# Second attention: a third query buffer, the projection inside the list loop, matmuls grouped by rows

## The edit

Queries get a third buffer, XT2, with room taken from SG; loads of queries wait for half tile x - 3 in place of x - 2 (keys still for x - 2). The projection moves from behind the next scores to behind the lists of head 11. In `scores` the products of two heads (48 rows) come first, then their two masks (128 rows); in `lists` the four matmuls of 128 rows come first, then the two of 48 rows, and the slot of side 1 is opened first.

```diff
@@ -69,7 +69,8 @@
             pass
 
         XT1 = ctx.enter_context(nc.sbuf_tensor("XT1", [P, 4096], F32R))
-        SG = ctx.enter_context(nc.sbuf_tensor("SG", [P, 8192], mybir.dt.bfloat16))
+        SG = ctx.enter_context(nc.sbuf_tensor("SG", [P, 4096], mybir.dt.bfloat16))
+        XT2 = ctx.enter_context(nc.sbuf_tensor("XT2", [P, 2048], F32R))
         AF = ctx.enter_context(nc.sbuf_tensor("AF", [P, 19300], F32))
         with nc.sbuf_tensor("AR", [P, 25600], F32R) as AR:
             pass
@@ -141,7 +142,8 @@
               "k": AR1[:, 4096:5120].rearrange("p (s c k) -> p s c k", s=2, c=DC),
               "v": AR1[:, 5120:6144].rearrange("p (s c k) -> p s c k", s=2, c=DC),
               "o": AR1[:, 6144:10240].rearrange("p (s h k) -> p s h k", s=2, h=4)}
-        qst = XT1.rearrange("p (r h k) -> p r h k", r=2, h=16)
+        qst = [v.rearrange("p (h k) -> p h k", h=16)
+               for v in (XT1[:, 0:2048], XT1[:, 2048:4096], XT2)]
         above = SG[:, 0:1536].rearrange("p (r k) -> p r k", r=3)
         less_big = SG[:, 1536:2048]
         ident_b, big_b, negbig_b = SG[:, 2048:2176], SG[:, 2176:2304], SG[:, 2304:2432]
@@ -961,7 +963,7 @@
 
 
         A1 = names("a1", "raw_qkv", "raw_wo", "wq_hi", "wq_lo", "wk_hi", "wk_lo", "wv_hi", "wv_lo", "wo_hi", "wo_lo",
-                   "tables", "vproj", "v", "vz", "stored0", "stored1", "kst0", "kst1", "qst0", "qst1", "mask", "mask_r",
+                   "tables", "vproj", "v", "vz", "stored0", "stored1", "kst0", "kst1", "qst0", "qst1", "qst2", "mask", "mask_r",
                    "ring_full", "ring_free", "kneg", "above", "tiny", "stat", "nmax", "thr", "acc", "cut", "tau",
                    "flag_ps", "exp", "final", "rinv", "pnorm", "turned", "pt", "pv", "o_hi", "o_lo", "yproj", "yadd")
         R1 = names("r1", "proj", "swap", "cos", "sin", "rot", "hi", "lo")
@@ -1026,9 +1028,11 @@
             for x in range(NB):
                 n, i, hf, W = tile_of(x)
                 b = n // QT
-                if x >= 2:
-                    sp.wait_ge(A1["ring_full"], keys_read(x - 2))
+                if x >= 3:
+                    sp.wait_ge(A1["ring_full"], keys_read(x - 3))
                 if n % QT == 0:
+                    if x >= 2:
+                        sp.wait_ge(A1["ring_full"], keys_read(x - 2))
                     for low in (0, 64):
                         for a, s in enumerate((0, 1, 0)):
                             src = scr[b, 4, s].rearrange("(c h) t -> c h t", c=HD1)
@@ -1038,8 +1042,8 @@
                     for j in range(2):
                         for a, s in enumerate((0, 0, 1)):
                             src = scr[b, 2 * hf + j, s].rearrange("(c h) t -> c h t", c=HD1)
-                            sp.dma_start(f32(qst[low + a * HD1:low + (a + 1) * HD1, x % 2, 8 * j:8 * j + 8]),
-                                         src[:, :, i * P:(i + 1) * P]).then_inc(A1[f"qst{x % 2}"], 16)
+                            sp.dma_start(f32(qst[x % 3][low + a * HD1:low + (a + 1) * HD1, 8 * j:8 * j + 8]),
+                                         src[:, :, i * P:(i + 1) * P]).then_inc(A1[f"qst{x % 3}"], 16)
 
         def pe_attn1(pe):
             for r in range(NI):
@@ -1071,30 +1075,32 @@
                 n, i, hf, W = tile_of(x)
                 if q == 0:
                     pe.wait_ge(A1[f"kst{hf}"], 96 * (n // QT + 1))
-                    pe.wait_ge(A1[f"qst{x % 2}"], 16 * 12 * (x // 2 + 1))
-                for h in range(4 * q, 4 * q + 4):
-                    dst = slot(scored(x, h))
-                    nc.tensor.matmul(dst[:, 0:W], qst[0:48, x % 2, h, :], kst[0:48, 4 * hf + h // G1, 0:W],
-                                     start=True, stop=False)
-                    nc.tensor.matmul(dst[:, W - P:W], ident_r, mask_r, start=False, stop=True)\
-                        .then_inc(A1["ring_full"], 1)
+                    pe.wait_ge(A1[f"qst{x % 3}"], 16 * 12 * (x // 3 + 1))
+                for pair in range(2 * q, 2 * q + 2):
+                    two = (2 * pair, 2 * pair + 1)
+                    for h in two:
+                        nc.tensor.matmul(slot(scored(x, h))[:, 0:W], qst[x % 3][0:48, h, :],
+                                         kst[0:48, 4 * hf + h // G1, 0:W], start=True, stop=False)
+                    for h in two:
+                        nc.tensor.matmul(slot(scored(x, h))[:, W - P:W], ident_r, mask_r, start=False, stop=True)\
+                            .then_inc(A1["ring_full"], 1)
 
             def lists(x, h):
 
                 n, i, hf, W = tile_of(x)
-                q, k = qst[:, x % 2, h, :], kst[:, 4 * hf + h // G1, 0:W]
+                q, k = qst[x % 3][:, h, :], kst[:, 4 * hf + h // G1, 0:W]
                 mark = above[:, h % 3, 0:W]
-                pe.wait_ge(A1["above"], 16 * before(x) + h + 1)
-                dst = slot(listed(x, h, 0))
-                nc.tensor.matmul(dst[:, 0:W], negbig_b, mark, start=True, stop=False)
-                nc.tensor.matmul(dst[:, W - P:W], ident_r, mask_r, start=False, stop=False)
-                nc.tensor.matmul(dst[:, 0:W], q[0:48], k[0:48], start=False, stop=True).then_inc(A1["ring_full"], 1)
                 if h % 8 == 0:
                     pe.wait_ge(A1["kneg"], 2 * (n // QT) + hf + 1)
-                dst = slot(listed(x, h, 1))
-                nc.tensor.matmul(dst[:, 0:W], ident_b, less_big[:, 0:W], start=True, stop=False)
-                nc.tensor.matmul(dst[:, 0:W], big_b, mark, start=False, stop=False)
-                nc.tensor.matmul(dst[:, 0:W], q[64:112], k[64:112], start=False, stop=True).then_inc(A1["ring_full"], 1)
+                over = slot(listed(x, h, 1))
+                nc.tensor.matmul(over[:, 0:W], ident_b, less_big[:, 0:W], start=True, stop=False)
+                pe.wait_ge(A1["above"], 16 * before(x) + h + 1)
+                nc.tensor.matmul(over[:, 0:W], big_b, mark, start=False, stop=False)
+                under = slot(listed(x, h, 0))
+                nc.tensor.matmul(under[:, 0:W], negbig_b, mark, start=True, stop=False)
+                nc.tensor.matmul(under[:, W - P:W], ident_r, mask_r, start=False, stop=False)
+                nc.tensor.matmul(under[:, 0:W], q[0:48], k[0:48], start=False, stop=True).then_inc(A1["ring_full"], 1)
+                nc.tensor.matmul(over[:, 0:W], q[64:112], k[64:112], start=False, stop=True).then_inc(A1["ring_full"], 1)
 
             def values(x, q):
 
@@ -1132,13 +1138,13 @@
 
             for x in range(-1, NB + 2):
                 xp = x - 1
-                if 0 <= xp < NB and tile_of(xp)[1] > 0:
-                    for h in range(16):
+                for h in range(16):
+                    if 0 <= xp < NB and tile_of(xp)[1] > 0:
                         lists(xp, h)
+                    if h == 11 and xp >= 1 and (xp - 1) % 2:
+                        project((xp - 1) // 2)
                 if x + 1 < NB:
                     scores(x + 1, 0)
-                if xp >= 1 and (xp - 1) % 2:
-                    project((xp - 1) // 2)
                 if 0 <= xp < NB and tile_of(xp)[1] > 0:
 
                     pe.wait_ge(A1["cut"], before(xp) + 1)
```

## The computation

```python
qr, kr = apply_rope(q, cos, sin), apply_rope(k, cos, sin)      # 32 heads of 16, 8 kv heads
draft = jnp.einsum('bhqd,bhkd->bhqk', qr, kr)
draft = draft + jnp.where(causal_future, neg, 0.0)
_, draft_indices = jax.lax.top_k(draft, 128)                   # per query row, of 512 keys
mask = jnp.full((B, H, Sq, Sq), neg).at[..., draft_indices].set(0.0)
scores = draft / np.sqrt(16) + mask                            # future keys stay masked
out = jnp.einsum('bhqk,bhkd->bhqd', softmax(scores), v)
return out.transpose(0, 2, 1, 3).reshape(B, Sq, D) @ Wo.T
```

## The kernel as it stood

| | before |
|---|---|
| time, median of 3 runs | 2530.96 us (2523.35 to 2538.25) |
| profiled execution | 2552.9 us, span 2551.1 us |
| PE busy | 2086.6 us (82%) |
| DVE busy | 1585.9 us (62%) |
| ACT busy | 1180.7 us (46%) |
| POOL busy | 792.5 us (31%) |
| PE granted clock, 1400 to 1500 us | 0.83 of full |
| PE granted clock, 1900 to 2000 us | 0.62 of full |

### Profiler output for the unedited kernel

How to read it: one execution, slowest core, us unless ns; L and a number is a source line. 1 busy time by engine, 2 the same in 40 slices (tenths; PEclk the granted TensorE clock), 3 DMA queues, 4 the chain that set the end, 5 groups by cost and what they waited for, 6 DMA issues and landing times. The chain is left out here.

```text
span 2551.1 us, 27638 instructions
## 1 busy us (share of the span) xinstructions
PE 2086.6 (82%) x8418; PEld 1441.7 (57%) x8426; DVE 1585.9 (62%) x3640; ACT 1180.7 (46%) x2963; POOL 792.5 (31%) x511
## 2 busy tenths in 40 slices
PE   6889999999986999878767688596679776966997
PEld 4777777777775788655334344333334433434786
DVE  3777777777776455653456688576567676842335
ACT  3555655665653333242625565444355366233221
POOL 3544544554542565432010011113000110222442
PEclk9999999999997999985565888767566777977999
DMA  3111111111101222133000000201000000000111
GB/s 141 31 70 54 52 63 53 52 70 46 60 26 53 99 99 93 62 102 55 1 13 13 13 12 2 25 3 23 13 13 4 10 13 13 1 13 29 50 49 46
DMA packets 48262, 104.72 MB, mean 41 GB/s; under 512 B 6032, under 2 KB 30992, under 8 KB 43664
## 3 DMA queue, kind: packets, MB, share of 16 engines
q1 hardware_dynamic: 48144, 103.40, 13.1%
HBM read 96.04 MB, written 7.34 MB: 41 GB/s over the span
## 5 line engine op out<-in xcount | busy, mean ns | idle before, releaser
L204 PE MATMUL PS<-XT,AR 128*128 128x512 f32 x2472 | 619.6, 406 | 25.6 <-POOL AR L811 12.3
L204 PE MATMUL PS<-AR 128*128 128x512 f32 (+2 forms) x2568 | 550.1, 369 | 25.0 <-POOL AR L321 13.1
L204 PEld LDWEIGHTS PS<-XT,AR 128*128 128x128 f32 x2472 | 470.8, 193 | 138.6 <-issue 16.4
L204 PEld LDWEIGHTS PS<-AR 128*128 128x128 f32 x2568 | 449.0, 195 | 119.5 <-POOL AR L321 16.1
L1268 POOL TENSOR_TENSOR AF<-AF 128x512 f32<-128x512 f32 (+3 forms) x64 | 148.5, 2321 | 987.9 <-DVE AF L1468 987.9
L1077 PE MATMUL PS<-AR,XT 48*128 48x128 f32 (+3 forms) x256 | 138.5, 541 | 230.7 <-issue 126.0
L1223 ACT ACTIVATE AF<-PS 128x512 f32<-128x512 f32 x160 | 91.6, 596 | 493.9 <-issue 298.2
L1410 DVE MAX8 BF<-PS 128x8 f32<-128x256 f32 (+2 forms) x384 | 208.0, 561 | 78.1 <-PE PS L1097 58.9
L1077 PEld LDWEIGHTS PS<-AR,XT 48*128 48x128 f32 x256 | 63.1, 247 | 281.6 <-issue 177.0
L1122 PE MATMUL PS<-AF,BF 128*128 128x512 f32 x320 | 190.4, 705 | 23.9 <-ACT AF L1223 23.9
L565 POOL TENSOR_TENSOR AF<-AF 128x512 f32<-128x512 f32 (+1 forms) x64 | 107.6, 1682 | 168.3 <-DVE AF L696 168.3
(11 more groups left out here) (173 smaller groups left out, 3564.3 us busy)
## 6 DMA issues: line engine op xcount, KB each, us to landing
AF<-in_mean_w SPq DMA_DIRECT2D x48, 448.0 KB, 3.3
AF<-in_ffn_w SPq DMA_DIRECT2D x14, 1536.0 KB, 6.6
AF<-in_attn_w SPq DMA_DIRECT2D x9, 1536.0 KB, 7.8
XT<-rope_scratch SPq DMA_DIRECT2D x192, 64.0 KB, 2.8
AF<-in_attn_w SPq DMA_DIRECT2D x9, 1024.0 KB, 5.0
AF<-in_ffn_w SPq DMA_DIRECT2D x11, 769.0 KB, 4.2
rope_scratch<-BF SPq DMA_DIRECT2D x20, 256.0 KB, 2.3
AR<-rope_scratch SPq DMA_DIRECT2D x24, 128.0 KB, 5.1
```

Source lines behind the costliest of these rows:

```text
L204: last = nc.tensor.matmul(dst, lhs(a, c), rhs(m, c), start=(first and k == 0), stop=(k == 3 * n - 1 and not more))
```

## Measured

New time over old: 0.9239, so faster.

The kernel after takes 2336.1 us, median of 4 runs (2332.43 to 2338.63), against 2527.15 us of before (2519.82 to 2538.25): ratio 0.9239, 95% interval 0.92 to 0.9279. That is 191 us less where 131 were forecast, and 9 us under the low end of the range.

What follows compares the result with a forecast made beforehand. VectorE was taken to carry the second attention's loop, idle mainly where TensorE is held at the next scores. 112 - 30 + 54 - 25 + 10 + 10 = 131 us off gave 2400 us, range 2345 to 2460.

Steps and rivals of the forecast that it cites:

- The hold at the queries: Second attention: TensorE waits at the next half tile's first scores, 124.8 us in 30 waits; the third buffer removes this.
- The projection, 112 us off: Projection moved between lists is ready before VectorE asks: six times 18.7 us, 112 us saved.
- The flag, 54 us off: VectorE's wait for the flag's matmul shrinks to near 1 us: six times 9, 54 us saved.
- The projection's cost inside the lists, 30 us: The projection's 12 matmuls, 569 ns each, delay the lists by up to 6.8 us: 30 us lost.
- ScalarE coming close, 25 us given back: ScalarE, its third count standing before the copies of the turned weights, comes close to holding VectorE: 25 us lost.
- Loads ahead of half tiles without lists, 10 us: Query loads before half tiles that have no lists start earlier: about 10 us saved.
- Grouping, 10 us: Grouped matmuls save 10 us, since VectorE is the slower side for most heads.
- the limit of 58.6 us: Most that grouping could save: VectorE's wait for the lists, 58.6 us.
- The fear that VectorE would lose 0.8 us a head: Both slots finish at a head's last two matmuls: 154 us lost over 192 heads, 2555 us; chance of slower 0.04.

## Review

### Why the prediction had the direction right and the size too small

The forecast was 2400 us (2345 to 2460); measured 2336.1, from 2527.15. The main cause of the outcome is twofold, the third buffer and the grouping, and the parts add up. With the third query buffer alone the kernel took 2436.6 us, 91 less than the 2527.55 of the kernel before that ran beside it; with the grouped matmuls alone 2452.57, 75 less; with the projection alone in the list loop 2503.17, 24 less. Their sum, 190 us, agrees with the measured 191; as each has an interval of 11 to 16 us either way, agreement to one microsecond is chance. The main cause of the miss is the grouping, put at 10 us: with only the grouping taken back out of the finished change the time was 2413.84, 78 us more.

- **The hold at the queries: right.** That TensorE stands at the next scores for queries asked for too late, and keeps projection and flag back, was the forecast's mechanism. With the third buffer alone TensorE's hold there fell from 126.0 us in twelve waits to 29.8 in two, VectorE's wait for the projection from 110.5 to 51.9 us and its wait for the flag from 66.0 to 22.0.
- **The projection, 112 us off: the wait is right, 110.5 to 0.** But the projection's new place does not earn this by itself: with the projection moved and two buffers kept, the flag's wait rose from 66.0 to 116.4 us, and only 24 us were won.
- **The flag, 54 us off: too much, measured 35.4.** The forecast let every hold go. Two remain, 10.93 and 13.26 us, where the second batch element's keys are loaded, because the change leaves the keys' wait as it was.
- **The projection's cost inside the lists, 30 us: too much.** Moved alone, it took a full-clock list loop from 25.3 to 28.1 us at 384 keys, and from 31.2 to 33.1 at 512: 2 to 3 us each in place of 5. All list loops together rose from 390.4 to 401.0.
- **ScalarE coming close, 25 us given back: it did not happen.** From the flag's read to the next step VectorE needed 361.7 us before and 357.3 after, and over the twelve half tiles its waits for ScalarE came to 35 us before and 33 after.
- **Loads ahead of half tiles without lists, 10 us: the right size for a wrong reason.** The first step with lists did start 10.2 us earlier, but with the third buffer alone it started at 1246.3 us, as before (1247.1), and with the grouping alone at 1236.7. With the scores alone ungrouped in the finished kernel it was back at 1246.3, so the grouped scores did it.
- **Grouping, 10 us: the step that failed.** Two things were wrong in it. First, VectorE was taken as the slower side for most heads. But six of the twelve list loops ran at a mean granted clock of 0.50 to 0.63, and there TensorE was the slower one: 65.6 of the 71.5 us that VectorE waited for the lists lie in those six. The first two of them, in the kernel before:

```profile
1250.00:1285.40 35.40, 34.24 (x100) 17.02 (x98) 21.12 (x70) 21.77 (x81) 0.00 (x0) 0.50 0.00 1
1339.40:1370.40 31.00, 30.46 (x99) 15.56 (x97) 20.49 (x70) 24.30 (x78) 0.00 (x0) 0.57 0.00 0
```

  The first number behind the comma is TensorE's busy time, the third VectorE's, the sixth the granted clock. TensorE is busy 34.24 of 35.40 us, VectorE 21.12. The second of these half tiles, after:

```profile
1299.40:1321.50 22.10, 21.34 (x99) 14.29 (x99) 18.82 (x70) 22.00 (x72) 0.00 (x0) 0.57 0.00 1
```

  At the same mean clock of 0.57 it takes 22.1 us in place of 31.0. In the other five the granted clock rose too, to between 0.74 and 1.00, and what the clock gave there is not separated from what the order gave. Second, the limit of 58.6 us that the forecast took from VectorE's waits named the lists only; the grouped scores gave 17 to 27 us beside it.
- **What the grouping does.** A head's two products of 48 rows lie on rows 0 to 47 and rows 64 to 111. Placed next to each other they start together, and a head of 256 keys takes 1.38 us at the half clock (granted 0.50) in place of 1.99. With a single 128-row matmul put between them, all else as in the finished change, the next matmul started 0.51 us after each, a head took 2.18 us, and the kernel 2420.1 us: 78 to 84 us more. Part of this comes without different rows: two products of the scores, both on rows 0 to 47, take 0.72 us next to each other at the half clock, where two with a 128-row mask after each took 1.02.

The Trainium skill, "TensorE: Matmul & The Clock Gate", section "The mechanism" of the part on packing small matmuls, says that matmuls on different row groups overlap, with starts about 4 ns apart; the trace agrees, as it has both products of a head start at 1303.47 us. The Trainium skill, "TensorEngine Tiling (Array Packing)", section "Tiling Modes", says that a change of the tiling mode drains the engine; the trace agrees in so far as two products on the same rows take 0.30 us less without a 128-row matmul between them, but that a drain takes this time is not shown.

The fear that VectorE would lose 0.8 us a head, since both slots are finished last, did not come true; no row had given that size. With the grouping alone its idle time at the picks fell from 78.1 to 22.5 us, and the first loop of 384 keys, at the full clock before, took 1.5 us longer for 16 heads.

### What to carry to other kernels

Matmuls with few rows were cheap here only next to each other, and cheapest where their operands lie on different partitions: look in the timeline whether they start together, and keep matmuls of 128 rows from between them. Price a stage at the clock that each of its stretches was granted, not at that of the one stretch you looked at, since which engine is slower changes with it. When a buffer ends a hold, list everything that stands behind it, and what else can still hold the same place (here the keys).

### What the hardware showed that was not expected

A TensorE that the trace shows busy for 34.24 of 35.40 us stayed at a granted clock of 0.50, the lower of its two levels (1.2 and 2.4 GHz), for the whole list loop. It was expected that the engine's stand at the queries lowered the clock, and that the buffer would bring it back. It did not: with the hold gone but the matmuls ungrouped, two loops of 256 keys ran at 0.53 and 0.58, and with the hold in place but the matmuls grouped at 0.72 and 0.76. So in these loops the order of the matmuls goes with the clock, and the hold much less; why is open. It does not go one way: the first loops of 384 and 512 keys ran at 1.00 before and at 0.80 and 0.85 with the grouping alone, where TensorE had less to do. The clock may also be part of why the profiled execution of before was 26 us above its median: one list loop of 384 keys took 39.8 us at 0.54 there, and the same loop 25.3 us at 1.00 with the buffer alone. That is not shown.
